# Layer 1's instruction queues in another order in a four-layer graph kernel on eight cores

**Trace summary.** One profiled execution on the slowest core, in us unless ns is written; L12 is line 12 of the kernel. 1 busy time (PEld: TensorE's weight loads), 2 busy tenths in 40 slices (PEclk: granted clock), 3 DMA queues, 4 the chain that ended last, 5 costly groups with the idle time before them and its releaser, 6 DMA issues.

```text
span 135.7 us, 2056 instructions; the slowest of 8 cores (132.4 to 135.7 us)
## 1 busy us (share of the span) xinstructions
PE 110.5 (81%) x715; PEld 94.5 (70%) x715; DVE 79.4 (59%) x236; ACT 54.6 (40%) x121; POOL 37.7 (28%) x70
## 2 busy tenths in 40 slices
PE   6744796796643699986997999699969989899890
PEld 6743685695542399966896888598858756697680
DVE  0616577566644575499665476866352293758443
ACT  4011574672225655182316824421237343214630
POOL 8632629004365000875100000241423003004200
PEclk9999689689655557997799999999999999999997
DMA  3699999300000000000000000000000000010102
GB/s 86 164 330 310 324 332 336 109 2 0 0 0 0 0 2 0 5 0 0 0 0 0 0 5 0 0 5 5 0 0 0 0 0 0 5 39 0 39 5 77
DMA packets 2682, 7.39 MB, mean 54 GB/s; under 512 B 432, under 2 KB 1328, under 8 KB 2416
## 3 DMA queue, kind: packets, MB, share of 16 engines
q1 hardware_dynamic: 2672, 7.26, 16.6%
HBM read 6.74 MB, written 0.52 MB: 54 GB/s over the span
## 4 chain that ended last, share of the span: by engine, by line
PE 57%; DVE 20%; DMA 6%; ACT 6%; issue 4%; POOL 3%; SPq 2%; DVEq 0%; ACTq 0%
DMA x_all<-in_dram 6%; PE pD L423 4%; PE pB L358 4%; PE pB L360 3%; PE pB L359 3%; PE pA L413 3%; DVE hb L1081 3%; PE pD L358 3%; PE pB L755 2%; PE pD L360 2%; PE pD L359 2%; PE pB L530 2%; PE pB L423 2%; PE pB L517 2%; DVE st L1023 2%
## 5 line engine op out<-in xcount | busy, mean ns | idle before, releaser
L1883 POOL TENSOR_TENSOR ve<-mv,epsln 128x1 f32<-128x1 f32 (+1 forms) x6 | 1.2, 208 | 44.2 <-DVE mv L1028 44.2
L1023 DVE BATCH_NORM_STATS2 st<-x_all 128x6 f32<-128x128 f32 x20 | 4.6, 280 | 7.1 <-DMA x_all<-in_dram 7.1
L1533 ACT ACTIVATE hsq<-hb 128x512 bf16<-128x512 f32 x8 | 5.0, 628 | 7.3 <-DVE hb L1076 7.1
L413 PE MATMUL pA<-kst,hb 128*128 128x128 f32 x24 | 4.8, 360 | 3.8 <-DVE hb L1081 3.8
L413 PEld LDWEIGHTS pA<-kst,hb 128*128 128x128 f32 x24 | 4.0, 193 | 4.1 <-DVE hb L1081 4.1
L423 PEld LDWEIGHTS pD<-in_s,hb 128*128 128x128 f32 x32 | 5.4, 261 | 1.9 <-issue 1.9
L423 PE MATMUL pD<-in_s,hb 128*128 128x128 f32 x32 | 5.7, 352 | 1.2 <-ACT hb L1540 1.2
L1540 ACT ACTIVATE hb<-pA,vec 128x256 f32<-128x256 f32 x12 | 4.9, 477 | 2.9 <-PE pA L413 2.9
L1081 DVE TENSOR_SCALAR hb<-hb,srs 128x512 f32<-128x512 f32 x8 | 5.6, 740 | 0.7 <-POOL srs L1908 0.7
L374 PE MATMUL pB<-ones 128*128 128x128 f32 x28 | 5.1, 362 | 1.0 <-DVE ones L951 1.0
L1869 POOL TENSOR_TENSOR cs_lo<-l,cs_hi 128x1024 fp32r<-128x1024 f32 x1 | 2.4, 2370 | 12.4 <-ACT cs_hi L1507 12.4
(11 more groups left out here) (415 smaller groups left out, 354.5 us busy)
## 6 DMA issues: line engine op xcount, KB each, us to landing
tail_s<-in_dram SPq DMA_DIRECT2D x1, 1280.0 KB, 17.4
raw_c<-in_dram SPq DMA_DIRECT2D x1, 1088.0 KB, 12.2
adjT_all<-in_dram SPq DMA_DIRECT2D x2, 512.0 KB, 7.4
prep_s<-in_dram SPq DMA_DIRECT2D x1, 740.5 KB, 14.5
gate_s<-in_dram SPq DMA_DIRECT2D x1, 576.0 KB, 12.9
x_all<-in_dram SPq DMA_DIRECT2D x2, 256.0 KB, 5.7
in_s<-in_dram SPq DMA_DIRECT2D x1, 512.0 KB, 7.6
out_dram<-x_all SPq DMA_DIRECT2D x4, 128.0 KB, 1.7
```

The source lines that it names most:

```text
L413: i = nc.tensor.transpose(bank_tr(p, half, k)[:, ((c % 2) * 2 + t) * P:((c % 2) * 2 + t + 1) * P], hb[p][:, 2 * half + t, c * P:c * P + P] ...
L1023: i = v.bn_stats(ln_st[k][0:n, q, :], tile)
L1533: s(hsq[:], hb[p][:, q, :], ACT.Square, accum_out=ssq[p][:, q:q + 1]).then_inc(done["hsq"], 1)
```

**Starting point.**

| | us |
|---|---|
| median of 3 runs | 136.75 (135.77 to 138.09) |
| the profiled execution's own time | 137.52 |
| its span on the slowest core | 135.7 |
| TensorE busy (matmul) | 110.5 (81%) |
| VectorE busy | 79.4 (59%) |
| ScalarE busy | 54.6 (40%) |
| GpSimd busy | 37.7 (28%) |

**Task.**

```python
h = relu(layernorm(x))
# layer 0, D = 128, H = 512
agg = epsilon * h + adj @ h
u = rmsnorm(agg @ W1 + b1) * rms_weight
x = x + silu(u) @ W2 + b2
# layer 1
h = relu(layernorm(x))                        # "norm2" in the kernel
c = relu(bn1(conv1d(h, conv1_w)))             # 1 tap
c = bn2(conv1d(c, conv2_w, pad=8))            # 17 taps along the nodes
x_conv = relu(c + h)
s = h @ w_se.T + b_se
A = exp(-squared_distances(s)) * mask
x_nmp = A @ relu(h @ w_msg.T + b_msg)
x = x + gru(x_conv, x_nmp, h)
# layers 2 and 3: a small graph convolution on 25 nodes, an attention
```

**Patch.** Nothing is computed in another way; calls stand in another order in each of four queues. On TensorE both output0 halves of pair 0 go ahead of pair 1's hidden0 products, pair 0's h2_transposes move between those products, and project_conv and project_dist of pair 0 go ahead of the transposes of pair 1. On VectorE the second norm of pair 0 goes ahead of the first bias of pair 1, and h2_low ahead of pair 1's first scaling. On ScalarE agg_high(1) and the squares of pair 1 come later, h2_high(0) and conv1_out(0) sooner. On GpSimd rstd2 of pair 0 goes ahead of rms of pair 1, and conv2_sums goes from behind rms(0, 1) to behind conv2_low_even.

```diff
--- before.py
+++ after.py
@@ -781,21 +781,21 @@
             hidden0_transposes(0, 0, 1)
             hidden0_transposes(0, 1, 0)
             hidden0_transposes(0, 1, 1)
+            output0(0, 0)
+            output0(0, 1)
             hidden0(1, 0)
-            output0(0, 0)
             hidden0(1, 1)
-            output0(0, 1)
+            h2_transposes(0, 0)
             hidden0(1, 2)
-            h2_transposes(0, 0)
+            h2_transposes(0, 1)
             hidden0(1, 3)
             constants3()
+            project_conv(0)
+            project_dist(0)
             hidden0_transposes(1, 0, 0)
             hidden0_transposes(1, 0, 1)
-            h2_transposes(0, 1)
-            project_conv(0)
-            project_dist(0)
+            hidden0_transposes(1, 1, 0)
             output0(1, 0)
-            hidden0_transposes(1, 1, 0)
             hidden0_transposes(1, 1, 1)
             conv2_odd(0, 1)
             conv2_odd(0, 2)
@@ -1380,20 +1380,20 @@
             hidden0_scale(0, 1)
             agg_low(1)
             split_conv1()
-            hidden0_bias(1, 0)
             batch_norms()
             residual0(0, 0)
             norm2(0, 0)
-            hidden0_bias(1, 1)
             residual0(0, 1)
             norm2(0, 1)
+            hidden0_bias(1, 0)
             norm2_apply(0, 0)
+            hidden0_bias(1, 1)
+            norm2_apply(0, 1)
+            split_dist()
             hidden0_bias(1, 2)
-            norm2_apply(0, 1)
             hidden0_bias(1, 3)
-            split_dist()
+            h2_low(0)
             hidden0_scale(1, 0)
-            h2_low(0)
             conv2_low()
             hidden0_scale(1, 1)
             y1_low(0)
@@ -1725,22 +1725,22 @@
             squares(0, 3)
             silu(0, 0, 0)
             silu(0, 0, 1)
-            agg_high(1)
             silu(0, 0, 2)
             silu(0, 0, 3)
+            agg_high(1)
             silu(0, 1, 0)
             silu(0, 1, 1)
             silu(0, 1, 2)
             silu(0, 1, 3)
+            conv2_high()
             squares(1, 0)
-            conv2_high()
             squares(1, 1)
+            h2_high(0)
             squares(1, 2)
             squares(1, 3)
-            h2_high(0)
+            conv1_out(0)
             silu(1, 0, 0)
             silu(1, 0, 1)
-            conv1_out(0)
             silu(1, 0, 2)
             silu(1, 0, 3)
             dist_squares(0)
@@ -1930,12 +1930,12 @@
             constants3_in()
             rms(0, 0)
             rms(0, 1)
-            conv2_sums()
-            rms(1, 0)
             rstd2(0, 0)
             rstd2(0, 1)
+            rms(1, 0)
             rms(1, 1)
             conv2_low_even()
+            conv2_sums()
             conv2_sums_low()
             rstd2(1, 0)
             xc_base(0)
```

**Estimate beforehand.** Bound by one cross-engine chain of pair 0 up to conv2, with no engine full. H2_low 6 to 7 us sooner, less 1 us given back and 1 us contention, leaves about 4.5: 132.2 us, between 129.0 and 135.2.

**After the run.** Change in run time: -5.3%.

The kernel after takes 129.2 us (128.74 to 129.54), the kernel before 136.78 us beside it: a ratio of 0.9467, interval 0.9399 to 0.9536. The gain is 7.6 us where 4.5 were forecast. The time lies just inside the range of 129.0 to 135.2, at its low edge. Ratios and their intervals compare fast runs alone, as some runs of any kernel on this chip fall into a slower state, while the times in us are medians of all runs, so that the two can differ, by up to 1 us here.

A forecast was written before the change was run, and what follows sets the result against it.

The forecast's parts named there:

- The sum on GpSimd: VectorE's second scaling of pair 0, 2.96 us beside the tap sum, returns to 0.87; about 2.1 us go.
- The order: Pair 0's residual0(0, 1) from 32.22 to near 28.5 us, h2_low from 42.73 to near 36; 6 to 7 sooner, sum included.
- The amount given back behind h2_low: Pair 1's scaling and transposes after conv1, output0(1, 0) at 3.75 us before conv2: 1 us; slowed second scaling: another 1.
- The contention at the new place: Moved sum and conv2_low_even, about 4.8 us of GpSimd work, can slow VectorE's second scaling of pair 1 by 1 us.
- Behind conv2's start: TensorE's queue is full from conv2 on, both pairs' work shifts with it; most reaches the end, 4.5 us kept.
- The rival: Pair 1's layer 0 becomes the chain, clock stays low: about 137 us or slightly slower; within 2% 0.15, slower 0.04.

The follow-up runs named there:

- the first measurement: Kernel after, unchanged, timed beside the kernel before (136.78 us): 129.2 us, ratio 0.9467.
- the second: Kernel after, unchanged, measured once more on another occasion beside the kernel before (136.87 us): 128.0 us, ratio 0.9356.

**Why the direction was right and the gain larger than forecast.**

The main cause of the measured gain is that pair 0's chain up to conv2 no longer waits behind pair 1's work, and that its own scaling no longer runs beside a GpSimd sum. The kernel took 129.2 us instead of 136.78. H2_low, the step just ahead of conv1, starts 9.4 us sooner (median over the cores 41.7 us before, 32.3 after), and nearly all of that reaches the end: the median core ends 8.9 us sooner, the slowest of each run 7.6 us in the first measurement and 8.9 in the second. Built up step by step, in ratios to the kernel before: the sum moved alone 0.9757 (about 3.3 us of 137), the early output halves and norm added 0.9517 (3.3 us more), the early second h2 transposes and ScalarE's early copy of their result added 0.9377 (1.9 us more), and conv1 ahead of pair 1's transposes added 0.9356 or 0.9467 on two occasions (nothing that can be measured).

- **The sum on GpSimd, forecast 2.1 us.** The mechanism was right and the size too small. VectorE's scaling of pair 0 went from 2.96 to 0.88 us, and with that call moved alone the kernel took 133.45 us against 137.03, a ratio of 0.9757 (0.9649 to 0.9865), and h2_low started 2.9 us sooner. What the forecast left out is the clock: TensorE stood still behind the stretched scaling, and on five of eight cores its granted clock was 0.66 to 0.84 between 25 and 30 us, with 10.7 us from the scaling to the second residual, where the other three had 1.00 and 9.1 us. With the sum moved it was 1.00 on all. The Trainium skill, page "GPSIMD Engine Reference", section "8. Key points", says that GpSimd and VectorE share their SBUF interfaces and contend when VectorE's instruction uses its two-port mode or has two SBUF inputs. The trace agrees for the second kind: beside a long GpSimd operation the subtraction of two SBUF tensors took 1.80 us instead of 0.73, while an addition that reads PSUM (L1114) took 0.75 us beside the sum and 0.75 without it. The scaling, with one SBUF tensor as its input, was stretched as well, to 2.07 to 2.98 us from 0.88; in which mode it runs no trace shows.
- **The order, forecast 4 to 5 us at h2_low.** Its direction was right, its size too small, and this is the term that was missed by most. Forecast were 28.5 us for the second residual and about 36 for h2_low, where that core shows 26.39 and 31.71. Between the two the forecast had 7.5 us; it took 9.9 to 10.7 us before and 5.3 on every core after. With the new order alone, the sum at its old place, h2_low started 6.0 us sooner and the kernel took 131.13 us. The old trace shows the wait that went:

```profile
35.46 0.59 DVE L1034 TENSOR_SCALAR xn<-x_all,mv,rs 128x128 f32<-128x128 f32 x2
...
38.17 0.88 DVE L1081 TENSOR_SCALAR hb<-hb,srs 128x512 f32<-128x512 f32 x2
...
40.87 0.64 PE L431 MATMUL pB<-kst,xn 128*128 128x128 f32 x2
```

  The normed tile (xn) had been ready at 36.05 us, and the load for its transpose began at 40.65. In between stood pair 1's transposes on TensorE, and these waited for pair 1's first scaling (hb), which had its root since 33.37 us and stood on VectorE behind pair 1's last bias and the split of the distance weights. Now the transpose runs at 29.87, right after 29.81. With the second transposes, h2_high and conv1 put back together, the ratio to the kernel before was 0.9517 instead of 0.9356, 2.2 us more, though in that kernel the late sum also stretched pair 1's second scaling to 2.98 us on six of eight cores.
- **The amount given back behind h2_low, forecast as 2 us.** From h2_low's start to the end of the core it took 92.3 us before (median) and 92.7 after, so only 0.4 us were lost. The forecast charged output0(1, 0), pair 1's output product, with 3.75 us, its price at the low clock, and put the return of the clock at nothing; on five cores the product took 1.95 us. What the later clock is worth in the old order was measured: with products of ones filling TensorE's waits the granted clock was 1.00 from 30 to 50 us, conv2 began 2.6 us sooner, the kernel took 135.48 us (1.6 us less), and from h2_low to the end it took 90.6 us. Against those 90.6 us the new order does give back 2.1. In the new order, however, the level of the clock in that product hardly matters for the end. On core 7 it fell, and TensorE waited less afterwards; the last line is core 2's:

```profile
37.88 3.56 PE L423 MATMUL pD<-in_s,hb 128*128 128x128 f32 x16
...
43.70 2.02 PE L423 MATMUL pD<-in_s,hb 128*128 128x128 f32 x16 [0.34 <-ACT hb L1540]
43.35 2.02 PE L423 MATMUL pD<-in_s,hb 128*128 128x128 f32 x16 [1.98 <-ACT hb L1540]
```

  From h2_low to the end core 7 took 92.6 us and core 2 92.6. In the kernel with the new order but the sum at its old place the product took 3.2 to 3.4 us on every core, and all eight took 92.6 to 92.8 us. The Trainium skill, page "TensorE: Matmul & The Clock Gate", section "What's actually happening", has it that a busy engine gets 2.4 GHz and an idle one is gated to 1.2. The trace agrees in kind: before, the clock stood at 0.53 between 35 and 40 us, after a wait of 2.1 us on TensorE at 33 us.
- **The contention at the new place, forecast as 1 us from the moved sum.** It is there, but in the kernel after another operation is its partner. Pair 1's second scaling (2.07 us instead of 0.88) and the remainder of conv1's output (1.80 instead of 0.73) run beside conv2_low_even, and they did so, 2.07 and 1.79 us, in the kernel in which the sum was back at its old place. Together that is 2.3 us on VectorE. The sum itself meets that scaling only where the h2 transposes are late, as above.
- **Behind conv2's start, forecast to reach the end nearly whole.** Conv2 begins 11 us sooner (51.4 us before, 40.4 after), and about 2 us of it are lost: from conv2's start to the end it takes 84.6 us, 82.6 before. The waits of core 2 between 39.5 and 50 us name the place:

```profile
ACT ds_x L1582 <- DVE ds_x L1114: 3.1, 1, 3.1
...
PE pD L423 <- ACT hb L1540: 2.0, 1, 2.0
```

  The columns are who waited for whom, us in total, times, and the longest. TensorE stood for 2.0 us ahead of output0(1, 1), between the taps of conv2, for the last silu; before, it did not wait there on any core. ScalarE came late to that, since it had waited 3.1 us for dist_rows of VectorE (L1114), which stood behind the stretched scaling and remainder. So the 2.3 us of contention may come back as this wait; that chain is read from the trace and was not tried by moving conv2_low_even.
- **The rival did not come, though a part of its mechanism did.** It had pair 1 as the new chain and about 137 us. Pair 1 does hold TensorE twice, 1.99 us ahead of its third transposes and up to 2.0 us ahead of output0(1, 1), which is why a fast output0(1, 0) brings nothing at the end, but that is paid out of the 9.4 us won at h2_low.

Open stay how the 7.6 us part exactly between order and clock, as both change at once in every kernel here but one, and how much of the 3.3 us of the sum is the clock between 25 and 30 us.

**What to carry to other kernels.**

With two independent items interleaved in strictly ordered queues, ask of each ready tile which instructions of the other item stand ahead of it, on every engine in turn; 4.6 us between a normed tile and its transpose could be read from the old trace. An elementwise operation on GpSimd is not free work in the background: look for which VectorE instruction it will run beside and what waits for that one. And where a stretch of TensorE shows a granted clock of 0.50 and the change closes the waits in it, price its products at the full clock as well, as a second case with its own chance; then ask what TensorE waits for next, since here a product that took 3.56 instead of 1.95 us left the core's end where it was.

**What the runs showed of the hardware.**

- On core 2 the clock did not fall in the new order although TensorE was busy for 3.01 and 3.02 of 5 us between 35 and 45 us, about as much as the 3.29 and 2.93 us before, where it stood at 0.53 and 0.50. On core 7 of the same run the first of these stretches had the same 3.01 us and a clock of 0.79. The busy share of a stretch of 5 us alone doesn't tell which level is granted.
- A wait of TensorE of more than 2 us can end at either level: in the kernel before, after the wait for the stretched scaling, core 2 (2.06 us) stood at 0.66 between 25 and 30 us and core 4 (2.73 us) at 1.00.
- GpSimd suffers from VectorE as well: its power operation on 128x2 elements (L1908) took 1.56 us beside VectorE's subtraction of two SBUF tensors, and 0.70 us alone; conv2_low_even took 2.86 us instead of 2.48, the sum 2.87 instead of 2.35, and 3.35 where it met pair 1's second scaling.
